# Attention over windows of 64 tokens: keys and queries projected for four tiles at once, the weighted sum between the score halves

## Chip, cores and metric

One Trainium2 chip; the program runs on all 8 cores, each on an eighth of the tokens. The metric is the device time of the slowest core in microseconds (us). Engines: PE (TensorE, matmuls), DVE (VectorE), ACT (ScalarE), POOL (GpSimd), SP (SyncE, which here only issues DMAs).

## The reference

Input: x of 512 batches x 64 tokens x 128 features, 8 heads of 32, float32.

```python
Q = jnp.einsum('bnd,hdk->bhnk', x, W_Q)
K = jnp.einsum('bnd,hdk->bhnk', x, W_K)
V = jnp.einsum('bnd,hdk->bhnk', x, W_V)
scores = jnp.einsum('bhnk,bhmk->bhnm', Q, K) * SCALE
attn = jax.nn.softmax(scores, axis=-1)
ctx = jnp.einsum('bhnm,bhmk->bhnk', attn, V)
ctx = ctx.transpose(0, 2, 1, 3).reshape(x.shape[0], x.shape[1], H * ATT)
return jax.nn.relu(ctx + x @ W_res)
```

## The kernel before

A core has 4096 tokens, as 32 tiles of 128 (two batches each); two tiles are a pair, so there are 16 pairs, q = 0 to 15, and LAST is 15. x comes transposed, features in the partitions. All tensors are float32; a projection is made with three matmuls (`three_products`) of parts in the type fp32r: x and w are each split in a rounded part (`x_hi`, `w_hi`) and the rest (`x_lo`, `w_lo`).

The work goes in steps, s = 0 to 16, and every engine has its own `step(s)`, which writes out by hand what it does in order. In step s, PE makes the scores of pair s in two halves (`first_scores`, `second_scores`, 32 matmuls each of 32 rows), projects keys and queries of pair s+1 (`project_keys`, `project_queries`, six matmuls of 256 columns each), projects values and residual of pair s-1 (`project_vr`, six of 512 columns), and sums the weighted values of pair s-5 (`attend`, 64 matmuls; for pairs in WIDE 32). LAG = 5 is that distance, and a step with s from 5 to 13 begins with `attend(s - LAG)`. Steps 14, 15 and 16 hold the end. `keep_busy` is filler: matmuls of zeros. The second half of the scores waits for the first (`half_scored`).

After the scores, DVE takes the row maxima (`maxima`, L574), subtracts them (`shift`, L583), and turns the result in blocks of 32 x 32 (`turn_blocks`, L598); ACT takes the exponential (`exp`, L490); 16 DMAs of 64 KB per two pairs move the blocks to where the sum needs them (`move_blocks`, L177), ten issued by SP and six by POOL. The last two pairs are turned by PE (`transpose`, L374) and need no DMA. The sum of weights comes out of `attend` as a 33rd column; DVE inverts it (L603) and scales the context (L609), POOL adds the residual (`add_residual`, L261), ACT applies the relu (`finish`, L505; `finish_last`, L510), SP stores. DVE (`round_x`, L637) and POOL (`rest_x`, L244) split x four pairs ahead.

PSUM has eight banks in four pairs: keys and queries (`kq_banks`: keys in one, queries in the other), scores, values and residual (`vr_banks`), context. ACT copies keys and queries out (L456, L460) and values and residual (`copy_vr`, L477, L481). Waits that matter: first scores of pair s wait for `queries_copied` and for `scores_shifted` of pair s-1; `attend(q)` waits for `scaled` of pair q-1, since its banks are read by that; `copy_vr(q)` waits for the sum of pair q-4 on PE and for POOL's `added` of pair q - R_RING, here q-4; `scale_context(q)` waits for `added` of q-4.

Of the kernel before, what the change touches and what calls it, by code (L numbers as in the profile page):

```python
# [7 lines left out]
def build_attention_program(nc: bass.Bass, x_t: bass.AP, w_t: bass.AP, out: bass.AP):  # L8

# [42 lines left out]
    with ctx:  # L52
# [16 lines left out]
        qT = [sb(f"qT{i}", [128, CHUNKS, PAIR]) for i in range(2)]  # L69
        kT = [sb(f"kT{i}", [128, CHUNKS, PAIR]) for i in range(2)]  # L70
# [37 lines left out]
        queries_copied = sem("queries_copied")  # L108
        first_keys_copied = sem("first_keys_copied")
# [72 lines left out]
        def _(sp):  # L182
# [6 lines left out]
            def step(s):  # L189
# [3 lines left out]
                for q in CTX_PAIRS.get(s, []):  # L193
                    if q in SINGLE_STORES:
                        store(2 * q, 2, finished, q + 1)
                    elif q % 2 == 1 and q < LAST:
                        store(2 * q - 2, GT, finished, q + 1)
# [13 lines left out]
            for i in range(O_RING):  # L211
                stores = sum(3 if g == groups - 1 else 2 if 2 * g in SINGLE_STORES else 1
                             for g in range(i, groups, O_RING))
                sp.wait_ge(stored[i], 16 * stores)

        @block.gpsimd
        def _(pool):
# [36 lines left out]
            def add_residual(q):  # L254
                g = q // 2
                i, u = g % O_RING, slice(q % 2 * 2, q % 2 * 2 + 2)
                if q % 2 == 0 and g >= O_RING:

                    pool.wait_ge(stored[i], g // O_RING * 16)
# [17 lines left out]
            rest_x(2)  # L277
            split_vr_weights()
            set_zeros(v_blocks[2:])
            set_ones()  # L280
            rest_x(3)
# [4 lines left out]
        def _(pe):  # L286
# [10 lines left out]
            def project_keys(q):  # L297
# [3 lines left out]
                else:  # L301
                    pe.wait_ge(x_split, q)
                if q == 2:

                    pe.wait_ge(first_keys_copied, 1)
                    pe.wait_ge(queries_copied, 1)
                elif q > 2:
                    pe.wait_ge(queries_copied, q)
# [12 lines left out]

            def score_rows(q, i):

                for c in range(CHUNKS):
                    for u in range(2):
                        for b in range(TB):
                            for j in range(2):
                                g = 2 * j + i
                                rows = slice(ATT * g, ATT * g + ATT)
                                tok = slice(u * TILE + b * N, u * TILE + b * N + N)  # L330
                                last = nc.tensor.matmul(score[j][N * b:N * b + N, u, 2 * c + i, :],  # L331
                                                        qT[q % 2][rows, c, tok], kT[q % 2][rows, c, tok],
# [3 lines left out]
            def first_scores(q):  # L336
                pe.wait_ge(queries_copied, q + 1)
# [11 lines left out]
            def project_vr(q):  # L349
# [4 lines left out]
                elif q == LAST - 1:  # L354
                    pe.wait_ge(queries_copied, PAIRS)
# [336 lines left out]
```

## Time and profile before

| | us |
|---|---|
| median of 3 runs | 107.78 (107.7 to 108.53) |
| execution that was profiled | 108.61 |
| its span, first to last instruction of the slowest core (core 2) | 106.8 |
| spans of the eight cores | 104.7 to 106.8 |
| busy in the span of core 2: PE / DVE / ACT / POOL | 96.7 / 76.9 / 76.9 / 58.3 |
| matmuls, each with a load of its stationary operand | 2338 |

Read it as one execution. Times in rows count from the start of the span of core 2. In a timeline row stand the start, the duration (of a merged group, from its first start to its last end), engine, line, operation, out<-in with shapes, the count, and in brackets the idle time before it with what ended it. Matmuls overlap: each row of a matmul is longer than the distance to the next one's start. In rows of the chain stand start, duration and the work that led to the end, laid end to end. Line numbers are those of the kernel before.

### The profile page before, as it was taken

To read this page: it belongs to the slowest core of one execution; us is meant where nothing else is said; L and a number is where in the kernel's file an instruction comes from. 1 tells how busy PE (TensorE), PEld (TensorE's weight loads), DVE (VectorE), ACT (ScalarE), POOL (GpSimd) and SP (SyncE) were. 2 spreads that over 40 slices of the span, in tenths; PEclk is the share of its full clock that TensorE was granted. 3 is DMA by queue.
4 is the path that set the end of the run, shared out by engine and by line. 5 is a ranking of instruction groups with operands and counts; after the bars stand their busy time and mean duration, and the time that the engine had idled before them with its cause. 6 is when DMAs were issued, how large, how long until landed. Compare 5 with 4: busy or idle time off the path is not lost.

```text
span 106.8 us, 5257 instructions; the slowest of 8 cores (104.7 to 106.8 us)
## 1 busy us (share of the span) xinstructions
PE 96.7 (91%) x2338; PEld 78.5 (73%) x2338; DVE 76.9 (72%) x101; ACT 76.9 (72%) x150; POOL 58.3 (55%) x92
## 2 busy tenths in 40 slices
PE   5998999999999999999999999999999999994600
PEld 2576787977978787878888888887878887783500
DVE  1622998989895979797979797988888752933730
ACT  4103566988988696979697979797979775795240
POOL 7006977392299079706971597339530953417410
PEclk9999999999999999999999999999999999999975
DMA  2869910065244406527462656373635663445624
GB/s 68 233 113 165 351 58 6 0 174 176 49 124 152 110 22 150 174 68 216 124 180 52 206 147 194 78 217 92 187 88 155 157 184 86 135 142 183 209 98 109
DMA packets 10167, 14.50 MB, mean 136 GB/s; under 512 B 2112, under 2 KB 6720, under 8 KB 10016
## 3 DMA queue, kind: packets, MB, share of 16 engines
q1 hardware_dynamic: 8512, 11.15, 37.4%
q0 software_dynamic: 1344, 2.76, 9.6%
q8 instruction: 18, 0.29, 1.4%
q10 hardware_dynamic: 288, 0.26, 1.0%
q14 instruction: 5, 0.04, 0.2%
HBM read 2.62 MB, written 4.19 MB: 64 GB/s over the span
## 4 chain that ended last, share of the span: by engine, by line
PE 89%; DVE 2%; ACT 2%; issue 1%; POOLq 1%
PE kq_banks L294 26%; PE vr_banks L294 21%; PE score_banks L331 19%; PE ctx_banks L397 14%; PE ctx_banks L405 6%; DVE context_sb L609 1%; POOLq L52 1%; PE kq_banks L397 1%; PE score_banks L374 1%; PE kq_banks L374 1%; ACT out_sb L505 1%; ACT out_sb L510 1%; ACT qT L460 1%; DVE inv_sum L603 1%; DVE zeros L653 0%
## 5 line engine op out<-in xcount | busy, mean ns | idle before, releaser
L477 ACT ACTIVATE v_blocks<-vr_banks 64x256 f32<-64x256 f32 x60 | 23.1, 385 | 10.6 <-PE vr_banks L294 9.6
L574 DVE TENSOR_REDUCE row_max<-score_banks 128x16 f32<-128x1024 f32 x16 | 19.6, 1224 | 12.2 <-PE score_banks L331 11.0
L261 POOL TENSOR_TENSOR out_sb<-res_sb,context_sb 128x512 f32<-128x512 f32 x15 | 19.2, 1282 | 15.1 <-DVE context_sb L609 14.4
L244 POOL TENSOR_TENSOR x_lo<-x_in,x_hi 128x256 fp32r<-128x256 f32 x15 | 11.0, 738 | 23.8 <-DVE x_hi L637 17.7
L331 PE MATMUL score_banks<-kT,qT 32*64 32x64 f32 x1024 | 22.2, 223 | 0.7 <-ACT qT L460 0.2
L177 POOL DMA_DIRECT2D probs_t<-probs x42 | 21.0, 506 | 3.3 <-ACT probs L490 3.3
L331 PEld LDWEIGHTS score_banks<-kT,qT 32*64 32x64 f32 x1024 | 17.8, 132 | 5.9 <-ACT qT L460 2.0
L294 PE MATMUL kq_banks<-x_hi,w_lo 128*128 128x256 f32 x60 | 20.4, 341 | 0.0
L397 PEld LDWEIGHTS ctx_banks<-v_blocks,probs_t 128*32 128x32 f32 (+1 forms) x864 | 13.7, 111 | 6.5 <-issue 6.5
L598 DVE STREAM_TRANSPOSE turned<-shifted 128x1024 f32<-128x1024 f32 x14 | 17.4, 1245 | 0.5
L397 PE MATMUL ctx_banks<-v_blocks,probs_t 128*32 128x66 f32 (+1 forms) x864 | 16.1, 222 | 1.8 <-DVE context_sb L609 1.6
L583 DVE TENSOR_TENSOR shifted<-score_banks,row_max 128x1024 f32<-128x1024 f32 x14 | 17.1, 1224 | 0.5
L294 PE MATMUL kq_banks<-x_lo,w_hi 128*128 128x256 f32 x60 | 17.2, 286 | 0.0
L294 PE MATMUL kq_banks<-x_hi,w_hi 128*128 128x256 f32 x60 | 17.1, 286 | 0.0
L490 ACT ACTIVATE probs<-turned 128x1024 f32<-128x1024 f32 x14 | 14.7, 1050 | 0.8 <-DVE turned L598 0.8
L294 PEld LDWEIGHTS kq_banks<-x_hi,w_lo 128*128 128x128 f32 x60 | 11.7, 195 | 2.2 <-DVE w_lo L559 0.3
L460 ACT ACTIVATE qT<-kq_banks 128x512 f32<-128x512 f32 x15 | 9.0, 598 | 4.4 <-PE kq_banks L294 4.3
L294 PE MATMUL vr_banks<-w_lo,x_hi 128*128 128x512 f32 x30 | 12.0, 399 | 0.0
L294 PEld LDWEIGHTS kq_banks<-x_lo,w_hi 128*128 128x128 f32 x60 | 11.7, 195 | 0.2
L294 PE MATMUL vr_banks<-w_hi,x_lo 128*128 128x512 f32 x30 | 11.8, 394 | 0.0
L505 ACT ACTIVATE out_sb<-out_sb 128x512 f32<-128x512 f32 x15 | 9.3, 628 | 3.5 <-POOL out_sb L261 3.5
L294 PE MATMUL vr_banks<-w_hi,x_hi 128*128 128x512 f32 x30 | 11.7, 389 | 0.0
(61 smaller groups left out, 113.1 us busy)
## 6 DMA issues: line engine op xcount, KB each, us to landing
probs_t<-probs SPq DMA_DIRECT2D x70, 64.0 KB, 2.5
probs_t<-probs POOLq DMA_DIRECT2D x42, 64.0 KB, 2.2
out<-out_sb SPq DMA_DIRECT2D x5, 512.0 KB, 4.1
out<-out_sb SPq DMA_DIRECT2D x5, 256.0 KB, 3.0
x_in<-x_t SPq DMA_DIRECT2D x1, 1024.0 KB, 12.4
x_in<-x_t SPq DMA_DIRECT2D x1, 512.0 KB, 9.0
w_in<-w_t SPq DMA_DIRECT2D x2, 128.0 KB, 2.8
x_in<-x_t SPq DMA_DIRECT2D x1, 256.0 KB, 3.4
```

What stands on the lines that cost most here:

```text
L177: eng.dma_start(probs_t[g % P_RING][to:to + BLOCK, n, :, :, :].rearrange("p u hp k -> p (u hp k)"), probs[g % 2][BLOCK * n:BLOCK * n + BLO ...
L244: nc.gpsimd.tensor_tensor(x_lo[:, c], x_in[:, c], x_hi[:, c].bitcast(fp32), ALU.subtract).then_inc(x_split, 1)
L261: nc.gpsimd.tensor_tensor(out_sb[i][:, u, :], res_sb[q % R_RING][:, :, :], context_sb[q % C_RING][:, :, :], ALU.add).then_inc(added, 1)
L294: last = nc.tensor.matmul(psum, stationary, moving, start=(n == 0), stop=(n == 2))
L331: last = nc.tensor.matmul(score[j][N * b:N * b + N, u, 2 * c + i, :], qT[q % 2][rows, c, tok], kT[q % 2][rows, c, tok], start=True, stop=True)
L397: last = nc.tensor.matmul(ctx_of(q)[to, u].rearrange("p (j hp) e -> p j hp e", j=2)[:, :, hp, :], stationary, v_blocks[q % V_RING][:, u, n ...
L477: last = nc.scalar.activation(v_blocks[q % V_RING][64 * j:64 * j + 64, :, b, :, j, 0:ATT], v[:, :, j, :, :], ACT.Copy)
L490: nc.scalar.activation(probs[q // 2 % 2][:, :, u, :].rearrange("p c u k -> p c (u k)"), turned[q % 2][:, :, :], ACT.Exp, scale=SCALE).then ...
L505: nc.scalar.activation(o, o, ACT.Relu).then_inc(finished, 1)
L574: nc.vector.tensor_reduce(out=row_max[q % 2][:, :], in_=score_banks[:, :].rearrange("p (h k) -> p h k", k=N), axis=AX.X, op=ALU.max).then_ ...
L583: last = nc.vector.tensor_tensor(shifted[q % 2][:, :].rearrange("p (kh h k) -> p h kh k", kh=2, h=2 * H), score_banks[:, :].rearrange("p ( ...
L598: nc.vector.transpose(turned[q % 2][:, :, :].rearrange("p c q -> p (c q)"), shifted[q % 2][:, :]).then_inc(turns_made, 1)
```

## The change

- `qT`, `kT` hold 512 tokens in place of 256. Pairs 0 and 1 are projected as before; from then on two pairs (a group) are projected at once into all of `kq_banks`, in matmuls of 512 columns: keys in even steps, queries in odd ones. A step has one such block of six matmuls in place of two of 256 columns. The last group is made in step 13.
- ACT copies 128 x 1024 at once, keys in even steps and queries in odd ones, as the last thing of its step.
- PE's order from step 5 on: first scores, `attend`, second scores, group projection, values. Values of pair 14 move into step 14, those of pair 15 ahead of the second scores.
- DVE inverts and scales behind the shift, ahead of the turn, in place of first in the step.
- Moves are issued 8 by SP and 8 by POOL; POOL issues them ahead of the residual sum. `rest_x` and `round_x` run five pairs ahead. `R_RING` is 5.
- Every store before the last pair's is of 256 KB (some were of 512 KB).
- Pair 15 is summed by 64 queries (in WIDE): 32 matmuls in place of 64.
- The relu of pair 15 is done by DVE in place of ACT.
- The second filler of step 0 is gone; keys of pairs 2 and 3 are projected there. POOL makes the rest of pair 3 ahead of the split of the value weights, and ACT rounds pair 3 ahead of its copies for pair 1.

```diff
-    WIDE = {LAST - 1}
-    SINGLE_STORES = range(LAST - 5, LAST)
-    V_RING, R_RING, C_RING, P_RING, O_RING = 4, 4, 4, 3, 3
-    SP_BLOCKS, POOL_BLOCKS = range(10), range(10, QB * QB)
+    WIDE = {LAST - 1, LAST}
+    V_RING, R_RING, C_RING, P_RING, O_RING = 4, 5, 4, 3, 3
+    SP_BLOCKS, POOL_BLOCKS = range(8), range(8, QB * QB)
...
+        qT = [sb(f"qT{i}", [128, CHUNKS, 2 * PAIR]) for i in range(2)]
+        kT = [sb(f"kT{i}", [128, CHUNKS, 2 * PAIR]) for i in range(2)]
...
+        group_psum = kq_banks[:, :].rearrange("p (c n) -> p c n", c=CHUNKS)
+        def group_columns(g):
+            return slice(2 * g * PAIR, 2 * (g + 1) * PAIR)
+        def query_copies(q):
+            return q + 1 if q < 2 else q // 2 + 2
...
             def step(s):
+                if s % 2 == 0 and s - 1 in DMA_PAIRS:
+                    pool.wait_ge(exped, s)
+                    move_blocks(pool, (s - 1) // 2, POOL_BLOCKS, pool_moved)
                 for q in CTX_PAIRS.get(s, []):
                     if q < LAST:
                         add_residual(q)
-                if s % 2 == 0 and s - 1 in DMA_PAIRS:
-                    pool.wait_ge(exped, s)
-                    move_blocks(pool, (s - 1) // 2, POOL_BLOCKS, pool_moved)
-                if s + 4 < PAIRS:
-                    rest_x(s + 4)
+                if s == 0:
+                    rest_x(4)
+                if s + 5 < PAIRS:
+                    rest_x(s + 5)
...
+            def project_group_keys(g):
+                pe.wait_ge(x_split, 2 * g + 1)
+                if g == 1:
+                    pe.wait_ge(first_keys_copied, 1)
+                    pe.wait_ge(queries_copied, 1)
+                else:
+                    pe.wait_ge(queries_copied, query_copies(2 * g - 1))
+                for c in range(CHUNKS):
+                    last = three_products(group_psum[:, c, :], slice(c * 128, c * 128 + 128), group_columns(g), False)
+                last.then_inc(keys_projected, 1)
+            def project_group_queries(g):
+                pe.wait_ge(group_keys_copied, g)
+                for c in range(CHUNKS):
+                    last = three_products(group_psum[:, c, :], slice(F + c * 128, F + c * 128 + 128),
+                                          group_columns(g), False)
+                last.then_inc(queries_projected, 1)
...
             def step(s):
-                if s < LAG:
+                if s < LAST:
                     first_scores(s)
+                    if s >= LAG:
+                        attend(s - LAG)
                     second_scores(s)
                     if s == 0:
                         keep_busy(3)
-                    project_keys(s + 1)
-                    project_queries(s + 1)
-                    if s == 0:
-                        keep_busy(3)
-                    else:
+                        project_keys(1)
+                        project_queries(1)
+                    if s < LAST - 1:
+                        project_group(s)
+                    if s > 0:
                         project_vr(s - 1)
-                elif s < LAST:
-                    attend(s - LAG)
-                    first_scores(s)
-                    project_keys(s + 1)
-                    second_scores(s)
-                    project_queries(s + 1)
-                    project_vr(s - 1)
-                elif s == LAST:
+                    if s == LAST - 1:
+                        project_vr(s)
+                elif s == LAST:
                     first_scores(s)
-                    project_vr(LAST - 1)
+                    attend(LAST - 5)
+                    project_vr(LAST)
                     attend(LAST - 4)
                     second_scores(s)
-                    project_vr(LAST)
                     transpose(LAST - 1)
...
+            def copy_group_keys(g):
+                act.wait_ge(keys_projected, g + 2)
+                if g >= 2:
+                    act.wait_ge(scored, 2 * g - 2)
+                nc.scalar.activation(kT[g % 2][:, :, :], group_psum, ACT.Copy).then_inc(group_keys_copied, 1)
+            def copy_group_queries(g):
+                act.wait_ge(queries_projected, g + 2)
+                nc.scalar.activation(qT[g % 2][:, :, :], group_psum, ACT.Copy).then_inc(queries_copied, 1)
...
-                for q in CTX_PAIRS.get(s, []):
-                    context(q)
+                if s == LAST:
+                    context(LAST - 5)
+                    context(LAST - 4)
                 maxima(s)
                 shift(s)
+                if LAG <= s < LAST:
+                    context(s - LAG)
                 if s in DMA_PAIRS:
                     turn_blocks(s)
```

## Rows read from the trace of the kernel before

**Rows 1.** Busy time in steps 5 to 14, core 2; with PEclk, DMA share, GB/s.

```profile
30.47:85.53 55.06, 55.06 (x1461) 46.13 (x1460) 46.28 (x58) 46.27 (x89) 34.12 (x51) 1.00 0.51 141
```

**Rows 2.** Chain of waits, one middle step; start, duration, work.

```profile
47.05 1.07 PE ctx_banks L397 x64
48.12 0.62 PE score_banks L331 x32
48.74 0.91 PE kq_banks L294 x6
49.65 0.62 PE score_banks L331 x32
50.27 0.91 PE kq_banks L294 x6
51.18 1.39 PE vr_banks L294 x6
```

**Rows 3.** Chain of waits, an early step and step 15.

```profile
14.29 1.62 PE kq_banks L294 x12
...
87.29 1.59 PE kq_banks L294 x6
```

**Rows 4.** Timeline of DVE in that middle step.

```profile
50.34 1.22 DVE L574 TENSOR_REDUCE row_max<-score_banks 128x16 f32<-128x1024 f32 x1 [0.67 <-PE score_banks L331]
51.59 1.22 DVE L583 TENSOR_TENSOR shifted<-score_banks,row_max 128x1024 f32<-128x1024 f32 x1
52.85 1.25 DVE L598 STREAM_TRANSPOSE turned<-shifted 128x1024 f32<-128x1024 f32 x1
...
54.19 0.25 DVE L603 RECIPROCAL inv_sum<-ctx_banks 128x16 f32<-128x16 f32 x1
54.48 0.69 DVE L609 TENSOR_TENSOR context_sb<-ctx_banks,inv_sum 128x512 f32<-128x512 f32 x1
```

**Rows 5.** Timeline of ACT in a middle step.

```profile
52.60 1.58 ACT L477 ACTIVATE v_blocks<-vr_banks 64x256 f32<-64x256 f32 x4 [0.79 <-PE vr_banks L294]
...
54.69 1.05 ACT L490 ACTIVATE probs<-turned 128x1024 f32<-128x1024 f32 x1
55.63 0.62 ACT L505 ACTIVATE out_sb<-out_sb 128x512 f32<-128x512 f32 x1
56.16 0.59 ACT L456 ACTIVATE kT<-kq_banks 128x512 f32<-128x512 f32 x1
```

**Rows 6.** Timelines of POOL and of SP's queue, middle steps.

```profile
60.76 1.28 POOL L261 TENSOR_TENSOR out_sb<-res_sb,context_sb 128x512 f32<-128x512 f32 x1
61.98 2.96 POOL L177 DMA_DIRECT2D probs_t<-probs  x6
...
50.24 8.75 SPq L177 DMA_DIRECT2D probs_t<-probs  x10
```

**Rows 7.** DMA issues of the page: count, KB each, us to landing.

```profile
probs_t<-probs SPq DMA_DIRECT2D x70, 64.0 KB, 2.5
```

**Rows 8.** Timelines of PE and POOL at the start.

```profile
11.97 0.82 PE L405 MATMUL ctx_banks<-zeros 128*128 128x512 bf16 x3
12.81 1.48 PE L331 MATMUL score_banks<-kT,qT 32*64 32x64 f32 x64
...
8.88 1.41 POOL L244 TENSOR_TENSOR x_lo<-x_in,x_hi 128x256 fp32r<-128x256 f32 x2 [6.05 <-ACT x_hi L464]
```

**Rows 9.** Timelines of PE and DVE near the end.

```profile
98.24 1.16 PE L397 MATMUL ctx_banks<-v_blocks,probs_t 128*64 128x66 f32 x32 [1.59 <-DVE context_sb L609]
...
97.01 0.69 DVE L609 TENSOR_TENSOR context_sb<-kq_banks,inv_sum 128x512 f32<-128x512 f32 x1
```

**Rows 10.** Timelines of DVE and ACT's queue, the last of each.

```profile
101.36 0.20 DVE L617 RECIPROCAL inv_sum<-score_banks 128x8 f32<-128x8 f32 x1
...
102.06 0.42 DVE L632 TENSOR_TENSOR out_sb<-vr_banks,context_sb 128x256 f32<-128x256 f32 x1
...
103.13 0.35 ACTq L549 DMA_DIRECT2D out<-out_sb  x1
```

More of the change, by code:

```diff
@@ L193, in step @@
                 for q in CTX_PAIRS.get(s, []):
-                    if q in SINGLE_STORES:
+                    if q < LAST:
                         store(2 * q, 2, finished, q + 1)
-                    elif q % 2 == 1 and q < LAST:
-                        store(2 * q - 2, GT, finished, q + 1)
             sp.dma_start(w_in[:, 0:F], w_t[:, 0:F]).then_inc(w_loaded[0], 16)
@@ L211, in _ @@
             for i in range(O_RING):
-                stores = sum(3 if g == groups - 1 else 2 if 2 * g in SINGLE_STORES else 1
-                             for g in range(i, groups, O_RING))
+                stores = 2 * len(range(i, groups, O_RING)) + (1 if (groups - 1) % O_RING == i else 0)
                 sp.wait_ge(stored[i], 16 * stores)
@@ L277, in _ @@
             rest_x(2)
+            rest_x(3)
             split_vr_weights()
@@ L320, in project_queries, with project_group @@
                 last.then_inc(queries_projected, 1)
+            def project_group_keys(g):
[14 more added lines that the diff above has]
+                last.then_inc(queries_projected, 1)
+            def project_group(s):
+                if s % 2 == 0:
+                    project_group_keys(s // 2 + 1)
+                else:
+                    project_group_queries(s // 2 + 1)
             def score_rows(q, i):
@@ L329, in score_rows @@
                                 rows = slice(ATT * g, ATT * g + ATT)
-                                tok = slice(u * TILE + b * N, u * TILE + b * N + N)
+                                tok = slice(q % 2 * PAIR + u * TILE + b * N, q % 2 * PAIR + u * TILE + b * N + N)
                                 last = nc.tensor.matmul(score[j][N * b:N * b + N, u, 2 * c + i, :],
-                                                        qT[q % 2][rows, c, tok], kT[q % 2][rows, c, tok],
+                                                        qT[q // 2 % 2][rows, c, tok], kT[q // 2 % 2][rows, c, tok],
                                                         start=True, stop=True)
@@ L453, in copy_keys @@
                 act.wait_ge(keys_projected, q + 1)
-                if q >= 2:
-                    act.wait_ge(scored, q - 1)
-                nc.scalar.activation(kT[q % 2][:, :, :], key_psum(q), ACT.Copy)
+                nc.scalar.activation(kT[0][:, :, columns(q)], key_psum(q), ACT.Copy)
             def copy_queries(q):
                 act.wait_ge(queries_projected, q + 1)
-                nc.scalar.activation(qT[q % 2][:, :, :], query_psum(q), ACT.Copy).then_inc(queries_copied, 1)
+                nc.scalar.activation(qT[0][:, :, columns(q)], query_psum(q), ACT.Copy).then_inc(queries_copied, 1)
+            def copy_group_keys(g):
[6 more added lines that the diff above has]
+                nc.scalar.activation(qT[g % 2][:, :, :], group_psum, ACT.Copy).then_inc(queries_copied, 1)
             def round_x(q):
@@ L505, in finish @@
                 nc.scalar.activation(o, o, ACT.Relu).then_inc(finished, 1)
-            def finish_last(u):
-                o = out_sb[LAST // 2 % O_RING][:, 2 + u, :]
-                act.wait_ge(last_added, u + 1)
-                nc.scalar.activation(o, o, ACT.Relu).then_inc(last_finished, 1)
             def step(s):
@@ L526, in step @@
                         finish(q)
-                if 1 <= s < LAST:
-                    copy_keys(s + 1)
-                    copy_queries(s + 1)
+                if s % 2 == 0 and 2 <= s < LAST - 1:
+                    copy_group_keys(s // 2 + 1)
+                elif s % 2 == 1 and s < LAST - 1:
+                    copy_group_queries(s // 2 + 1)
             a, b = X_LOADS[0]
@@ L536, in _ @@
             round_x(2)
+            round_x(3)
             copy_keys(1)
             copy_queries(1)
-            round_x(3)
+            copy_group_keys(1)
             for s in range(PAIRS):
@@ L545, in _ @@
                 finish(q)
-            for u in range(2):
-                finish_last(u)
             act.wait_ge(last_finished, 2)
@@ L569, in copy_first_keys @@
                 dve.wait_ge(keys_projected, 1)
-                nc.vector.tensor_copy(kT[0][:, :, :], key_psum(0)).then_inc(first_keys_copied, 1)
+                nc.vector.tensor_copy(kT[0][:, :, columns(0)], key_psum(0)).then_inc(first_keys_copied, 1)
             def maxima(q):
```

31 lines of the change are left out of this document (16 added, 15 removed).

## The prediction

> **What bounds the kernel now.** I read the cores first: the slowest, core 2, spans 106.8 us, and its execution took 108.61 us, so 1.8 us lie around the span; the median of the runs is 107.78, 0.83 below that execution. Then the stretch of the ten steps s = 5 to 14 by engine: TensorE (PE) is busy 55.06 of 55.06 us at a granted clock of 1.00, its upper level of 2.4 GHz, DVE and ACT 46.3, POOL 34.1 [rows 1]. So PE sets the pace there, and the chain of waits confirms it: step after step it runs through PE alone. One middle step is the six pieces of [rows 2]: sum of pair s-5 1.07, half the scores 0.62, keys 0.91, half the scores 0.62, queries 0.91, values and residual 1.39; with rounding 5.51 us in all. What PE does is the cost, until something else comes later than PE. At the end the picture changes: there PE stands idle for a while, as told below.
>
> **Projections for four tiles.** Matmuls of 256 columns start 0.12 apart (keys and queries together take 1.62 for twelve in an early step), matmuls of 512 take 1.39 for six [rows 2, 3]. Twelve of 256 stream in 1.43, six of 512 in 1.39: per step the streaming itself gives almost nothing, 0.04. The gain is in the seams: a block of projections behind scores pays about 0.1 on entry and, ahead of scores or sums, about 0.1 on exit. Six matmuls of 512 with both seams are one row, 1.59 [rows 3]. An early step becomes scores + 1.59 + 1.39 in place of 1.62 + 1.39 + scores, so -0.03 for each of steps 1 to 4: -0.1. A middle step had two such blocks and now has one: 1.07 + 2 x 0.62 + 1.59 + 1.39 = 5.29, which is -0.22. Between scores and the sum there is a seam which before doesn't have; its cost lies between 0 and 0.1 (the seam of other kinds), and I take 0, since at that spot PE waits anyway, as follows.
>
> A place where a rule and the trace differ: in back-to-back use, 512-column matmuls here stand 0.23 apart (1.39 for six, at full clock) [rows 1, 2]. The Trainium skill, TensorE: Matmul & The Clock Gate, section "Back-to-back issue gap", gives a sustained 131 ns for N=512 beside an isolated gap of N/2.4 + 2.5 ns. By the first figure a block of six would take 0.8 us and by the second 1.3; the trace stands by the second.
>
> **DVE's new deadline.** DVE's step in before: maxima 50.34, shift 51.59, turn 52.85, then the inverse 54.19 and the scaled context 54.48, 0.69 long [rows 4]. The change puts inverse and scale right behind the shift, and the sum of the next pair on PE between the score halves waits for that scale. Counted from the end of the second score half in the chain (50.27): 0.07 to the maxima, 1.25, 1.26 to the end of the shift, 0.29, 0.69 = 3.56, and 0.02 for the release. PE gets there after 1.59 + 1.39 + 0.62 = 3.60 in the chain's pieces, which begin 0.07 after the first matmul really starts, so 3.53. PE waits 0.05 to 0.1. I take a middle step of 5.36, -0.15. Bounds: -0.22 (no wait, no seam) and -0.05 (0.1 of wait and a seam of its own). The next scores need only the shift: 0.07 + 1.25 + 1.26 = 2.58 against 2.98, met. DVE's whole step is then about 1.25 + 1.26 + 0.29 + 0.69 + 1.25 + 0.2 for rounding x = 4.9 of 5.36; it doesn't become the bound.
>
> **ACT's order.** Per step ACT copies values and residual (2.09 from start to the start of the exponential), exponential 0.94, relu 0.53, then keys and queries [rows 5]. It now makes one copy of 1024 columns in place of two of 512; the exponential is the nearest row for 1024 columns, 1.05 against two of 0.59, so some 0.1 is saved. At an odd step the copy is that of queries: PE ends the block about 4.0 into the step, the copy lasts until 5.1, the scores start at 5.36. Ahead of it ACT is free at 0.11 + 2.09 + 0.94 + 0.53 = 3.7. At even steps keys have nearly a whole step. So the copy is covered with some 0.25 to spare; with that cover gone it costs what it is late, five times.
>
> **POOL and the moves.** A residual sum takes 1.28, six issues 2.96, so 0.49 each [rows 6]. Eight issues take 3.95, and they now stand ahead of the sum of residuals. At an even step POOL starts them when the exponential ends (3.2 into the step), is through at 7.2, adds until 8.5, which is 3.1 into the next, odd step; ACT's relu asks for it there at 3.1. That is met with nothing to spare, but 0.3 later would still be absorbed before the query copy. The deeper residual ring lets ACT's value copy ignore that sum. POOL's work of two steps is 3.95 + 2 x 1.28 + 2 x 0.7 for the rest of x = 7.9 of 10.7. SP, which took 8.75 for ten issues [rows 6], gets 7.0 for eight and one more store issue: looser. The moves in all have three steps until their use, except the last: issued from about 3.3 into step 14 over 6.2, plus 2.5 for landing [rows 7], they are there some 6.6 into step 15, 0.4 after PE could use them, and that is covered by the wait for the shift of pair 15, below. Stores of 256 KB carry the same bytes: nothing.
>
> **Start.** Three filler matmuls at 11.97 stood ahead of the scores at 12.81 [rows 8]; in their place come the six key matmuls of pairs 2 and 3, 1.39 plus an exit. The scores of pair 1 move from 12.81 to about 13.46: +0.65. The rest of x they need comes from POOL, which has pairs 1 and 2 done at 10.29 [rows 8] and pair 3 at 11.0, ahead of 11.97. From there the early steps are met as before.
>
> **The end.** PE's step 15 starts (sum of pair 10, 1.07, and half the scores, 0.62, ahead of the block at 87.29 [rows 3]) at 85.60 in the chain, and the last output is issued at 103.13 [rows 10]: 17.5 us. After: values of pair 15 are ahead of the second score half, values of pair 14 are in step 14, whose length stays 5.36. I lay it out from step 15's start: second scores end 5.0; transposes of pair 14 wait for ACT's value copy of pair 14, which waits for POOL's sum of pair 9 (3.1) and ends 5.3, so 5.3 to 6.2; sum of pair 12 to 7.7, held by the moves; shift of pair 15 on DVE ends 7.95 (it starts behind context 11), so the transposes of pair 15 run 8.0 to 9.0 (0.5 of idle, new); sums of 13, 14, 15 to 10.0, 11.1, 12.2. DVE's last two halves of some 1.1 each [rows 10] and 0.3 to 0.4 each for the relu that comes to it: 15.0. That is 2.5 less than 17.5. Summing pair 15 by 64 queries gives no time: pair 14, summed so, takes 1.16 for 32 matmuls, and 64 narrow ones take 1.07 [rows 2, 9]. The relu on DVE against ACT: 0 within 0.2.
> Of these 2.5 us 1.6 are the idle time before pair 14 [rows 9], though every value that pair 14 needs is there. What fits is the supply of instructions: PE has 2338 pairs of load and matmul, its transfers of instructions come in blocks, and the dense end eats one in little over 3 us. The change takes 119 pairs out (84 of projections, 32 of pair 15, 3 fillers) and puts 0.5 us of idle into that dense part, so I take the pause as gone. Bounds: gone (1.6) or wholly there (0).
>
> **Sum against the profiled execution:** +0.65 - 0.1 - 10 x 0.15 - 2.5 = -3.45. 108.61 becomes 105.2; against the median, 107.78 - 3.45 = 104.3; I say 104.4.
>
> **Rivals.** (1) The pause stays, since the supply is late wherever the end is dense. For it: the releaser named had ended at 97.70, half a us before, so that no engine accounts for the pause [rows 9], and the change makes the end no less dense apart from that gap. Against: fewer instructions between the last transfers. Time: -1.85, 105.9. (2) A middle step loses its gain: the copy of queries is late at odd steps or the sum waits 0.2 for DVE. Then the steps stay at 5.5 and 1.5 is lost: 105.8; with (1) as well, 107.4. (3) Slower: POOL's moves ahead of the residual sum. If its eight issues and the sum end 1.2 later than 3.1 into the odd step, ACT's relu holds the copy of queries, and PE stands 0.9 at each of five odd steps and then again in step 15, 5.4 in all: 109.7 at the median. It decides from 0.3 of lateness; at 0.9 of it, 0.6 per stop, the whole gain is gone. For it: nothing to spare at that hand-over. Against: POOL has 2.7 of 10.7 idle, so no lateness is carried over. (4) A denser PE loses its clock. The rows show 1.00 with PE busy throughout [rows 1], so there is no room to be denser. A clock lower by a fifth in the ten steps would add 0.2 x 53 = 11 us: 115.
> The Trainium skill, TensorE: Matmul & The Clock Gate, Part 1 ("The HAM clock gate"), advises to reckon with 1.95 GHz in place of 2.4 for dense matmuls on all cores. In this case's trace the eight cores do such work at a granted 1.00, so by that rule (4) should already be seen.
>
> **Chances.** Forecast 0.58, (1) 0.17, (2) 0.14, (3) 0.07, (4) 0.01; 0.03 for things between. A change of 1% (1.08 us) is about what a measurement of this kernel can tell. Forecast, (1) and most of (2) are faster: 0.84; the same 0.10 (part of (2) with (1), and (3) at half its price); slower 0.06. The range: below, -0.22 per middle step without a seam gives 103.6, and 103.3 with the relu's 0.2; above, (2) with half of (1), 106.7.
>
> **What would show it.** Middle steps in the chain of 5.29 to 5.40 with one six-fold block in each; a wait of PE's sum for DVE's context of under 0.1; ACT's query copy ending before the value block ends; scores of pair 1 at about 13.5; step 15 starting near 84.7; no idle time in PE before the sum of pair 14; from step 15 to the last issue some 15 us. Wrong would be: an idle time ahead of first scores in even steps released by the copy, relu waits on POOL above 0.5, a middle step of 5.5.

## The result, and the profile after

| | before | changed |
|---|---|---|
| median, us (6 runs each, same chip) | 107.74 (107.48 to 108.53) | 114.78 (113.52 to 116.07) |
| profiled execution | 108.61 | 114.92 |
| spans of the cores | 104.7 to 106.8 | 107.4 to 113.1 |

Two of the six runs of the changed kernel (115.67 and 116.07) fell into a slower state of the chip, and the ratio leaves them out: 1.0586 (95% interval 1.0539 to 1.0633), 6.3 us slower, where 104.4 (103.3 to 106.7) was forecast. The page's head, its busy row, the row of the granted clock and its chain, of the slowest core (core 3):

```profile
span 113.1 us, 4995 instructions; the slowest of 8 cores (107.4 to 113.1 us)
...
PE 97.2 (86%) x2219; PEld 75.4 (67%) x2219; DVE 84.5 (75%) x103; ACT 75.6 (67%) x134; POOL 65.2 (58%) x106
...
PEclk9999999999999999999995999859999999999995
...
q8 instruction: 17, 0.28, 1.0%
...
PE 68%; DVE 22%; issue 6%; ACT 1%
```

PE is busy for 97.2 us, as before (96.7), though it has 119 matmuls less. The clock has two dips, in slices 22 and 27, and 6% of the chain is "issue": PE waited for nothing that the profile shows. Both lie in the middle steps. The chain of waits there, from the second scores of step 9 into step 11; start, duration, work:

```profile
55.65 0.62 PE score_banks L360 x32
56.28 0.90 PE kq_banks L304 x3
57.17 1.76 issue
58.94 1.44 PE kq_banks L304 x3
60.37 2.35 PE vr_banks L304 x6
62.73 0.62 PE score_banks L360 x32
63.35 1.07 PE ctx_banks L426 x64
64.42 0.62 PE score_banks L360 x32
65.04 1.58 PE kq_banks L304 x6
66.62 1.36 PE vr_banks L304 x6
67.98 0.62 PE score_banks L360 x32
...
68.63 1.14 PE ctx_banks L426 x64
69.76 0.27 PE score_banks L360 x8
70.04 2.65 issue
72.69 0.92 PE score_banks L360 x19
73.61 2.71 PE kq_banks L304 x6
```

Read the undisturbed step first, from 62.73 to 67.98: 0.62 + 1.07 + 0.62 + 1.58 + 1.36 = 5.25, the pieces of the forecast, with no wait for DVE. It answers to the middle step of 5.51 in [rows 2]. Then the two pauses, 1.76 and 2.65, one in the middle of a block of keys and one in the middle of the second scores. Neither stands at a wait of the program, and on this core what follows each takes longer: the values 2.35 and not 1.36, the queries 2.71 and not 1.58. The first pause is there on all eight cores (1.5 to 2.0), the second on six (1.8 to 2.9); cores 4 and 6 lack it. The windows show the clock around them. Start and end, length, busy time of PE, weight loads, DVE, ACT, POOL, then granted clock, DMA share, GB/s:

```profile
52.65:57.15 4.50, 4.50 (x137) 3.47 (x136) 4.47 (x6) 4.10 (x8) 4.24 (x8) 1.00 0.84 259
58.90:62.60 3.70, 3.66 (x9) 2.59 (x8) 2.81 (x5) 1.02 (x1) 2.01 (x2) 0.54 0.23 76
62.66:67.91 5.25, 5.25 (x141) 4.25 (x140) 2.73 (x4) 4.63 (x8) 1.72 (x4) 1.00 0.12 24
72.70:77.60 4.90, 4.90 (x36) 3.75 (x35) 3.87 (x5) 1.03 (x1) 0.42 (x1) 0.66 0.23 75
```

The same view of core 2, behind its first pause, which was as long (1.76):

```profile
57.75:61.45 3.70, 3.70 (x105) 2.98 (x104) 2.78 (x5) 2.47 (x5) 2.03 (x2) 1.00 0.23 76
```

Ahead of the first pause the granted clock is 1.00 with PE busy throughout. Behind it the clock is 0.54, nearly the lower level of 1.2 GHz, until 62.60; behind the second the mean is 0.66. So core 3 pays for each pause twice, but that isn't a rule: core 2 kept 1.00 behind the same pause. In all, four of the eight first pauses (cores 0, 3, 4 and 6) and all six second ones are followed by some 3.4 us or more at the lower level. On core 3 step 9 took 8.84 us, step 11 9.72, against some 5.33 for the undisturbed steps (5.25 to 5.36): 3.5 and 4.4 more, of which 1.76 and 2.65 are idle time and the rest, some 3.5 together, clock.

What PE waits for is in the DMA part of the page. Just one packet of instructions (q8) moves in each of the windows 56.4 to 56.7 and 70.2 to 70.4, and none between 61 and 70.2:

```profile
q8 instruction: 1, 0.02, 18.8%
```

```profile
q8 instruction: 1, 0.02, 28.8%
```

The first starts at 56.55 and PE resumes at 58.94; the second at 70.29 and PE resumes at 72.69: 2.4 us both times (2.3 to 3.2 over all cores), and the second starts when PE already stands (70.04). A packet has 16 KB (17 packets carry 0.28 MB). PE has 2219 matmuls and 2219 loads, 4438 instructions. The Trainium skill, Advanced Engine Details and Errata, section "ISA Cache", puts 256 instructions into a line of 16 KB; by that 4438 make 17.3 lines, and the 17 packets of the trace agree.

The places of the pauses show the same. Number PE's instructions on record (loads, matmuls and its few waits) in the order of their starts. The first one behind the two pauses is number 2235 and number 2747, on every core that has them (one less where a record is missing): 512 apart. In the traces of all kernels of this document there are 222 stretches of more than 0.4 us that the profile puts down to "issue", and each of them ends at a number 187 + 256 k, less up to two missing records; so does the pause at the end of the kernel before (4539). These places are the borders of the blocks.

Where the profiled execution of core 3 departs from the forecast, laid out by the first scores of step 5 (S5), those of step 15 (S15) and the last output issue:

| us | forecast | core 3 | core 2 |
|---|---|---|---|
| S5 | 31.1 | 31.54 | 30.31 |
| S5 to S15 | 53.6 | 62.5 | 60.3 |
| S15 to last issue | 15.0 | 15.7 | 15.6 |

### The profile page after: what moved, and what is told of

Read it like the earlier page. It is cut to its first block, busy times and chain, and to the rows that moved or that the text cites. A ratio compares the mean times of both kernels' runs of the same rounds, so it can differ in the third digit from the quotient of the medians.

```text
span 113.1 us, 4995 instructions; the slowest of 8 cores (107.4 to 113.1 us)
## 1 busy us (share of the span) xinstructions
PE 97.2 (86%) x2219; PEld 75.4 (67%) x2219; DVE 84.5 (75%) x103; ACT 75.6 (67%) x134; POOL 65.2 (58%) x106
## 4 chain that ended last, share of the span: by engine, by line
PE 68%; DVE 22%; issue 6%; ACT 1%
PE kq_banks L304 18%; PE vr_banks L304 16%; PE score_banks L360 15%; PE ctx_banks L426 12%; DVE row_max L603 5%; DVE x_hi L671 5%; DVE shifted L612 4%; PE ctx_banks L434 3%; DVE turned L627 2%; DVE context_sb L638 1%; PE kq_banks L426 1%; DVE shifted L618 1%; PE score_banks L403 1%; PE score_banks L426 1%; DVE context_sb L651 1%
## 5 line engine op out<-in xcount | busy, mean ns | idle before, releaser
L188 POOL DMA_DIRECT2D probs_t<-probs x56 | 27.8, 503 | 11.1 <-ACT probs L524 10.9
L360 PE MATMUL score_banks<-kT,qT 32*64 32x64 f32 x1024 | 23.1, 225 | 4.6 <-issue 2.7
L360 PEld LDWEIGHTS score_banks<-kT,qT 32*64 32x64 f32 x1024 | 18.4, 134 | 12.5 <-issue 6.2
L627 DVE STREAM_TRANSPOSE turned<-shifted 128x1024 f32<-128x1024 f32 x14 | 17.3, 1238 | 0.2
L304 PE MATMUL kq_banks<-x_hi,w_lo 128*128 128x512 f32 (+1 forms) x32 | 14.6, 458 | 2.7 <-issue 1.8
L493 ACT ACTIVATE qT<-kq_banks 128x1024 f32<-128x1024 f32 x7 | 7.2, 1026 | 9.2 <-PE kq_banks L304 9.2
L304 PE MATMUL kq_banks<-x_lo,w_hi 128*128 128x512 f32 (+1 forms) x32 | 12.9, 404 | 0.0
L304 PE MATMUL kq_banks<-x_hi,w_hi 128*128 128x512 f32 (+1 forms) x32 | 12.7, 396 | 0.0
L671 DVE CAST x_hi<-x_in 128x256 fp32r<-128x256 f32 x12 | 11.1, 934 | 0.0
L489 ACT ACTIVATE kT<-kq_banks 128x1024 f32<-128x1024 f32 x7 | 7.2, 1027 | 4.4 <-PE kq_banks L304 4.4
```

The lines of the kernel that those rows point to most:

```text
L188: eng.dma_start(probs_t[g % P_RING][to:to + BLOCK, n, :, :, :].rearrange("p u hp k -> p (u hp k)"), probs[g % 2][BLOCK * n:BLOCK * n + BLO ...
L304: last = nc.tensor.matmul(psum, stationary, moving, start=(n == 0), stop=(n == 2))
L627: nc.vector.transpose(turned[q % 2][:, :, :].rearrange("p c q -> p (c q)"), shifted[q % 2][:, :]).then_inc(turns_made, 1)
L671: nc.vector.tensor_copy(x_hi[:, columns(q)], x_in[:, columns(q)]).then_inc(more_x_rounded, 1)
```

## The experiments

Each is the changed kernel or the kernel before with an edit. Ratios are to the kernel before, timed on the same chip. **T** below is the theory that PE's instruction supply sets the pauses.

**The order of steps 5 to 14 taken back; all else of the change stays.**

```diff
+                if LAG <= s < LAST - 1:
+                    attend(s - LAG)
+                    first_scores(s)
+                    project_group(s)
+                    second_scores(s)
+                    project_vr(s - 1)
...
-                maxima(s)
-                shift(s)
                 if LAG <= s < LAST:
                     context(s - LAG)
+                maxima(s)
+                shift(s)
```

> The changed kernel with the order of PE's step taken back (sum of pair s-5, first scores, the group block, second scores, values) and DVE's context ahead of the maxima again; the group projection of 512 columns stays. Supply theory (PE's instructions come in blocks of 256, and the run first scores, sum, second scores eats 256 in 2.3 us while the moves hold the DMA engines): the longest dense run is now 192 instructions, so the idle times of 1.8 and 2.1 to 2.9 us in steps 9 and 11 go, or shrink under 0.5; steps of 5.5 us, since there are two blocks with both seams; total 107.5 to 109.5. Rival (the casts of x on DVE that end only with POOL's sum are the cause, by making everything behind them late): the two idle times without a named releaser stay and the total stays above 112.

109.45 us, ratio 1.0121 (1.0054 to 1.0188). No pause without a releaser in the middle steps, which take 5.60 and 5.75 in turn. PE waits at most 0.21 there, for the shift, in every second step. Core 3's chain runs through DVE from 41.9 to 50.2, and so twice more (53.3 to 61.5 and 64.6 to 72.9); of its pieces:

```profile
44.42 1.25 DVE turned L633
45.67 1.20 DVE x_hi L677
...
48.93 1.23 DVE shifted L618
50.16 0.14 issue
```

By the ratios, 5.0 of the 6.3 us hang on the order. That these steps are longer than the 5.51 of before comes in part from DVE, which has a rounding copy of 1.2 in its way in every second step and is busy for 10.4 of 11.4 us from 50.3 to 61.7.

**Moves split 10 and 6, as before.**

```diff
-    SP_BLOCKS, POOL_BLOCKS = range(8), range(8, QB * QB)
+    SP_BLOCKS, POOL_BLOCKS = range(10), range(10, QB * QB)
```

> The changed kernel with 10 moves issued by SP and 6 by POOL. Supply theory in the form that a faster burst of moves delays the blocks of instructions: the burst takes 8.5 us in place of 6 at a lower DMA share, a block gets through earlier, and the pauses shrink by a third or more: 111 to 113.5. Supply theory in the form that only the dense order counts: pauses stay, 114 to 115. POOL's sum in even steps starts 1 us earlier, so the long cast of step 7 (2.0 us) gets shorter or moves out of the way: -0.5 at most. Rival (split is the whole cause): back to 108 or less.

114.12, ratio 1.0558 (1.0485 to 1.0631). The first pause stays on all cores (1.4 to 2.3), the second on seven (1.9 to 2.7). PE's wait of 0.7 for the shift in step 8 is gone, but every core has a pause of 0.6 to 2.0 at a border near the end.

**POOL's residual sum ahead of its moves, as before.**

```diff
                 for q in CTX_PAIRS.get(s, []):
                     if q < LAST:
                         add_residual(q)
+                if s % 2 == 0 and s - 1 in DMA_PAIRS:
+                    pool.wait_ge(exped, s)
+                    move_blocks(pool, (s - 1) // 2, POOL_BLOCKS, pool_moved)
```

> The changed kernel with POOL's residual sum ahead of its moves again. Port theory (a rounding copy of x on DVE that meets a sum on POOL ends only when that has ended): no copy above 0.6 us is left in steps 5 to 10 (before the edit 2.0, 1.5 and 1.8 to 2.0), and PE's wait of 0.7 + 0.2 for the shift in step 8 is gone: -0.9. Supply theory says that the two pauses without releaser stay: 113 to 114.2 in all. Rival (the casts carry most of the loss): below 111.

116.06, ratio 1.0756 (1.0683 to 1.0829): a miss, too low by 2. DVE's rounding copies shrink (from 2.0 at most to 1.0) and PE's wait for the shift in step 8 goes, but there are more pauses (0.6 to 1.9, in three or four places), and at the end the sum of pair 12 waits 2 to 3.1, on most cores for the moves. POOL's order was not the fault.

**The same instructions at other places: 56 fillers of 73 columns for 8 of 512.** 48 more matmuls with their loads put 96 instructions ahead of everything, for nearly the same time.

```diff
-            keep_busy(8)
+            for _ in range(56):
+                nc.tensor.matmul(ctx_banks[:, 0:73], zeros[:, 0:128], zeros[:, 0:73], start=True, stop=True)
```

> The changed kernel with its first eight filler matmuls of 512 columns in 56 of 73: 96 more instructions of PE ahead of everything, in the same time. Supply theory: every border between blocks comes 96 instructions earlier in the program, so the pause now in the group block of step 9 (some 268 instructions into the step) comes, if it comes, some 172 in, inside the sum; that of step 11 (some 212 in) some 116 in, in the sum too; total within 3 us of the changed kernel either way, as the borders meet the moves otherwise. Rival (a semaphore or a buffer at that place of the program): the pauses stay between the same instructions and the time stays at 114.8 within 0.7.

118.75, ratio 1.0988 (1.0892 to 1.1084): the pauses moved, as T wants, but there are more of them, and the time is 4 above the change where within 3 was expected. Chain of core 2:

```profile
39.79 1.04 issue
...
46.24 1.79 issue
...
53.42 1.40 issue
...
60.06 2.52 issue
```

Now the pauses fall in steps 6, 7, 8 and 9: three among the second scores and the last in the sum, each some 13 matmuls earlier in its step than the one before. Behind most of them the clock stays at 1.00: on core 0, with four pauses of 0.8 to 1.9, its mean over the span is 0.995, and the kernel is the slowest here. A wait of the program or an instruction that is slow by itself would have stayed at its place.

**Half the moves left out from the fourth group on** (the sums of pairs 6 and later then use old blocks).

```diff
...
+        def few(blocks, g):
+            return blocks if g < P_RING else blocks[:len(blocks) // 2]
...
-            for i in blocks:
+            for i in few(blocks, g):
```

> The changed kernel with half of the moves left out from the fourth group on (8 of 16 DMAs of 64 KB, 4 per engine, for pairs 6 to 15; the others' blocks keep old weights, so the weighted sums of these pairs are not the reference's). The order on PE, and with it the dense run, stays. Supply theory with the DMA burst as the second half of the cause: the bursts at steps 8 and 10 last 3 us in place of 6, a block of instructions gets on the queues 2 to 3 us earlier, and the idle times of step 9 and 11 (1.8 and 2.1 to 2.9) shrink below 1 or vanish: 108 to 111. If the dense order alone were enough: both stay, 113.5 to 115 (POOL's sum then also no longer meets the cast of step 7: -0.9).

112.33, ratio 1.0393 (1.0334 to 1.0452). The first pause remains on all cores, the second on seven; core 2's chain:

```profile
55.59 1.22 issue
...
66.35 1.79 issue
```

They are shorter on most cores (1.76 and 2.13 on the same core of the change), so the burst of moves may lengthen them; the whole burst isn't needed for them.

**The kernel before, with 64 more instructions in its first filler.**

```diff
-            keep_busy(8)
+            for _ in range(40):
+                nc.tensor.matmul(ctx_banks[:, 0:102], zeros[:, 0:128], zeros[:, 0:102], start=True, stop=True)
```

> The kernel before with its first eight filler matmuls of 512 columns in 40 of 102: 64 more instructions of PE ahead of everything, in the same time. Supply theory: the border between blocks that now lies ahead of the sum of pair 14 comes into the middle of the sum of pair 13, with the one ahead of it more than 5 us earlier, so the idle time of 0.8 to 1.7 before pair 14 goes: 106.2 to 107.2, and no new one above 0.5. Rival (something that PE waits for there by semaphore): the idle time stays at its place and the time within 0.4 of the kernel before.

108.58, ratio 1.0034 (1.0001 to 1.0067). The place was hit: the pause that stood ahead of the sum of pair 14 [rows 9] now splits the sum of pair 13 in its middle, 64 instructions earlier (core 6's chain):

```profile
95.36 0.67 PE kq_banks L397 x32
96.03 1.84 issue
97.87 0.67 PE kq_banks L397 x32
```

The time was not: the next border, 256 instructions on, now falls ahead of the end and brings a second pause of 0.45 to 2.1 in the sum of pair 15.

**The kernel before with the new order alone.** No projection of groups, no new split; `R_RING` is 5, since DVE's context needs it.

```diff
-                    attend(s - LAG)
                     first_scores(s)
-                    project_keys(s + 1)
+                    attend(s - LAG)
                     second_scores(s)
+                    project_keys(s + 1)
                     project_queries(s + 1)
```

> The kernel before with only the order of the middle steps changed: first scores, sum, second scores, then keys and queries by pairs of tiles as before, values; DVE's context behind the shift; R_RING 5. Supply theory: the dense run of 256 instructions is there, so pauses of 1 to 3 us without releaser come in one to three steps, near the moves; slower than the kernel before by 2 to 6 us: 110 to 114. Rival (the projection for four tiles, its copies or the split of moves make the loss): within 1 us of the kernel before, or faster by 1 to 2 us, as two seams per step go.

117.53, ratio 1.0892 (1.0829 to 1.0955). Core 3's chain has the same pauses, at other places:

```profile
43.29 1.59 issue
...
50.23 1.48 issue
...
56.87 2.15 issue
```

The order alone makes the whole loss, and more than the whole. The change is 3% faster than this kernel; how much of that its other edits win is not shown, as the borders lie elsewhere in the steps, and where they lie moved the time by as much (118.75 against 114.78).

**Two mixtures on the kernel before.** Pair 15 by 64 queries with 44 fillers of 93 columns; then the same with the change's order of steps 14 and 15 and `R_RING` 5.

```diff
-    WIDE = {LAST - 1}
+    WIDE = {LAST - 1, LAST}
```

> The kernel before with pair 15 summed by 64 queries (32 matmuls in place of 64) and the first eight fillers in 44 of 93 columns. The nearest border between blocks of instructions then lies 200 instructions from the end, in the middle of the sum of pair 13, with 64 instructions less behind it. Supply theory: the pause there is that of the shifted kernel before (1.3 to 1.8) or less, but the second one near the end (0.5 to 2.1, inside the sum of pair 15) goes: 106.2 to 107.5. Rival (the sum of pair 15 isn't bound by the count of instructions; the pause at the end is a matter of the stores): as the kernel before, 107.7 to 108.5.

108.88, ratio 1.0101 (1.0070 to 1.0131): a miss; pauses of 0.9 to 1.4 remained at the end of four cores.

```diff
+                    if s == LAST - 1:
+                        project_vr(s)
...
+                    attend(LAST - 5)
+                    project_vr(LAST)
```

> As the other one, with the end of the changed kernel besides: values of pair 14 in step 14, those of pair 15 ahead of the second scores, R_RING 5. Steps 5 to 13 stay those of the kernel before. The prediction's layout of the end gives 12.2 us from the first scores of step 15 to the end of the last sum, but step 14 is 1.4 longer, so that only the pause and the waits can differ: 106.5 to 107.5. It puts 0.5 us of idle time ahead of the transposes of pair 15; if the supply uses it, the pause in the sum of pair 13 is under 0.8. Rival: the changed end costs by itself, 108.5 or more.

108.27, ratio 1.0054 (1.0031 to 1.0077): a miss too. The pauses are down to 0.6 at most, but PE waits 0.6 to 0.8 for the shift ahead of the transposes of pair 15.

**The change with a thinner dense stretch.** Half of the sum's matmuls are left out for pairs 1 to 9, and five fillers take about their time; 202 instructions stand between two projection blocks in place of 256. All waits, moves and other engines' work stay.

```diff
+                thin = 1 <= q <= LAST - 6
+                for _ in range(5 if thin else 0):
+                    nc.tensor.matmul(ctx_banks[:, 264:512], zeros[:, 0:128], zeros[:, 0:248], start=True, stop=True)
...
-                        for n in range(0, QB, 2 if q in WIDE else 1):
+                        for n in range(0, QB // 2 if thin else QB, 2 if q in WIDE else 1):
```

> The changed kernel with half of the matmuls of the sum left out for pairs 1 to 9 (those for 64 of the 128 queries of a tile, so the output lacks these) and, in their place, five filler matmuls of 248 columns, about the same time on PE in 10 instructions in place of 64. Order, copies, moves, buffers and waits stay as they are; the dense run of first scores, sum and second scores has 202 instructions in place of 256. Supply theory: no pause of 1 us or more without releaser in steps 6 to 14, and PE's clock stays at 0.98 or more: 108.5 to 111. Rival (the place of the sum between the halves, with its wait for DVE, or the moves' burst makes the pauses by itself): they stay in steps 9 and 11, 113.5 to 115.

111.33, ratio 1.0311 (1.0279 to 1.0344), and no pause of 0.3 or more on any core between 30 and 92 us; there the clock is 1.00 on all of them, and over the span their mean clocks are 0.978 to 0.994 (0.949 to 0.979 in the change). A step of core 5:

```profile
60.65 0.62 PE score_banks L360 x32
61.28 0.69 PE ctx_banks L420 x5
61.97 1.05 PE ctx_banks L429 x32
63.02 0.62 PE score_banks L360 x32
63.64 1.59 PE kq_banks L304 x6
65.23 1.38 PE vr_banks L304 x6
```

All its middle steps take 5.95. Thirty-two matmuls of the sum still take 1.05, as 64 did, so the fillers add 0.62 (5.95 less 5.33) to each of nine steps, about 5.6 us. Without that work the kernel would be near 105.8; that is an estimate, and no kernel here has both the full sum and no pauses. The edit does two things at once: fewer instructions in the dense stretch, and blocks that last longer (6.1 to 8.6 us from border to border between 38 and 71 us on core 3, where the undisturbed ones of the change last 5.0 to 5.9).

**The same with POOL's sum first.**

```diff
                     if q < LAST:
                         add_residual(q)
+                if s % 2 == 0 and s - 1 in DMA_PAIRS:
+                    pool.wait_ge(exped, s)
+                    move_blocks(pool, (s - 1) // 2, POOL_BLOCKS, pool_moved)
```

> The same with POOL's residual sum ahead of its moves. Port theory: the long casts and PE's wait of 0.7 + 0.2 for the shift in step 8 go too, 0.9 to 1.8 less than the kernel of the same name without this edit: 107.5 to 109.5; steps 6 to 13 of 5.3 to 5.4 us throughout. If it stays at the time of the other one, the casts cost nothing on the path.

115.15, ratio 1.0676 (1.0617 to 1.0735): a miss by 6. The steps are 5.95 again; the loss stands at the end, in core 2's timeline:

```profile
99.17 1.11 PE L429 MATMUL ctx_banks<-v_blocks,probs_t 128*32 128x66 f32 x32 [3.13 <-DMA probs_t<-probs]
```

POOL's moves of the last group queue behind a residual sum that waits for a context. The change's order on POOL is needed.

No version ran faster than the kernel before.

## Why the prediction was wrong

**The step that failed: the middle step.** It was priced as PE's work, plus seams, plus a wait for DVE: 5.36, ten times, 53.6 in all. The ten steps took 62.5 on core 3 and 60.3 on core 2. The work and the wait are right (5.25 to 5.36 where nothing else happens, core 3; PE's sum waits for the context by 0.07 to 0.2). What is missing is the supply of instructions. The forecast named it, but looked for it only at the end ("the dense end eats one in little over 3 us") and took it as gone, counting matmuls over the whole kernel. At the end it was nearly gone (0.3 or less at the last border on seven cores, 0.86 on core 0); it came in the middle. The new order alone makes the pauses (117.53), the old order removes them from the middle (109.45), a thinner stretch in the same order removes them too (111.33 with 5.6 of extra work), and more instructions ahead move them (118.75; and by exactly 64 in the kernel before).

**How the order does it, as far as the traces show.** To pass a border without a pause, PE needs the packet of the next block to have started some 2.4 us before. So two things count: how long a block lasts, and how late after its first instruction the next packet starts.

The first pause has a short block. Two score halves around the sum are 128 matmuls with their loads, 256 instructions, in 0.62 + 1.07 + 0.62 = 2.3 us, with no projection between. A step of the change has 283 of the numbered instructions, so a border lies 27 earlier in each step, and only in step 9 does a block coincide with that stretch: on core 3 number 1979 starts at 53.88, with the first scores, and PE has eaten the block by 57.17, after 3.3 us. The next packet starts at 56.55, 2.67 after the border, and is too late. But a short block isn't enough: before, the sum and one half are 192 instructions in 1.69, with the keys behind them 256 take 3.1 [rows 2], and core 3 has such a block of 3.0 us from 74.60. Its packet starts at 74.59, and nothing waits.

The second pause has no short block. Number 2491 starts at 64.69, in the second scores of step 10, and PE gets to the end of that block at 70.04, after 5.35, no faster than elsewhere. But the packet starts only at 70.29, 5.6 after the border, though the core's DMA engines did nothing for the first 2.3 us of it (core 3; the share is the last but one):

```profile
64.69:67.00 2.31, 2.31 (x34) 1.90 (x26) 1.86 (x2) 2.06 (x4) 0.81 (x2) 1.00 0.00 0
```

On core 4 the packet of the same border starts 1.3 after it, on core 6 0.8, and neither has the pause. Such late packets come with the order. Between 30 and 85 us the latest starts 2.4 after its border in the kernel before, 2.3 with the order taken back, but 5.9 in the change and 4.9 with the order alone; with the thinned sum one of all starts 4.2 late, in a block of 8.6 us, and the others within 2.0. So the order makes packets late, and that is shown; how it does is not.

**The size.** On core 3 step 9 lost 3.5 and step 11 4.4. Of the 8.9 by which its ten steps exceed the forecast, 7.9 are these two. None of the rivals had it: (1) is this mechanism, but kept at the end and with its idle time alone. The 115 of rival (4) is near the measured time by chance: it stands for a clock lower by a fifth over all ten steps, and the mean clock of core 3 was 0.957.

**The lower clock** was not expected at all. Rival (4) asked whether a denser PE loses its clock; it doesn't, the dense stretch has 1.00. What fell was the clock behind some pauses, and on core 3, behind both, it cost nearly as much as they did: 3.5 beside 4.4.

**DVE's step and the rounding copy.** The 0.2 for rounding x doesn't hold where the copy meets POOL's sum. DVE's copies, POOL's residual sum and PE's wait of core 3:

```profile
43.79 1.96 DVE L671 CAST x_hi<-x_in 128x256 fp32r<-128x256 f32 x1
```

```profile
40.35 3.93 POOL L188 DMA_DIRECT2D probs_t<-probs  x8 [0.65 <-ACT probs L524]
44.29 1.29 POOL L269 TENSOR_TENSOR out_sb<-res_sb,context_sb 128x512 f32<-128x512 f32 x1
```

```profile
L671 DVE CAST x_hi<-x_in 128x256 fp32r<-128x256 f32 x12 | 11.1, 934 | 0.0
```

```profile
48.28 0.69 PE L360 MATMUL score_banks<-kT,qT 32*64 32x64 f32 x32 [0.72 <-DVE shifted L612]
```

The copy ends at 45.75, 0.17 after POOL's sum, and the twelve copies take 0.93 each in the mean. As POOL's eight issues stand ahead of its sum, the sum slid under the copy. PE then waits 0.72 for the shift and 0.2 for the context in step 8. All cores have that wait; it costs 0.8 once, so DVE did become the bound in one step, against the forecast. With the thinned sum, whose steps are 5.95, copies of up to 1.4 us (core 1) brought PE no such wait.

**ACT's order, POOL's moves and rival (3).** Right: no first scores wait for a copy of queries, and the relu's waits on POOL don't reach PE.

**Start.** Core 2 came as forecast: 4.96 from the first scores to those of pair 1 against 4.33, +0.63 for +0.65. Core 3 did not: the key block of pairs 2 and 3 waits for the rest of x, and the scores of pair 2 for a shift that stands behind two long rounding copies.

```profile
11.98 0.50 PE L304 MATMUL kq_banks<-x_hi,w_lo 128*128 128x512 f32 x1 [0.90 <-POOL x_lo L252]
...
12.66 3.31 DVE L671 CAST x_hi<-x_in 128x256 fp32r<-128x256 f32 x2
...
18.51 1.47 PE L360 MATMUL score_banks<-kT,qT 32*64 32x64 f32 x64 [0.52 <-DVE shifted L612]
```

On core 3 the 256 KB of x that hold these pairs landed 7.8 us after their issue, on core 2 3.7. The forecast took one core's landing for all; before, fillers stood at that place and needed nothing.

**The end.** 15.6 to 15.7 against 15.0, and 17.5 before: the layout was right, with the three last sums 1.0 to 1.5 apart where 1.1 was forecast, PE idle for 0.64 (core 2) and 0.36 (core 3) ahead of the transposes where 0.5 was, and 3.1 from the end of the last sum to the last issue on core 2 against 2.8.

Summing by 64 queries gave no time, as said: 1.11 for 32 matmuls.

**What stays open.** What makes a packet late. On core 3 one starts at 60.47 and the next at 70.29, 9.8 us later, when PE had run dry; in between PE took some 500 instructions (six value matmuls, step 10, and 104 matmuls of step 11, each with a load), close to two blocks. On core 6, which has no second pause, packets start at 59.5, 64.1, 69.3 and 74.3. The moves run in part of that time, but half of them changed little, and core 3's packet was late before they began. Nor do the runs show why the clock falls behind one pause and not behind another of the same length.

## What to carry to other kernels

Count instructions along PE's order, not only columns. In this kernel a block of 256 of them (128 matmuls with loads) had to last 2.4 us plus the time by which the next packet starts late: at most 2.4 with long projections between the short matmuls, up to 5.9 with the short ones gathered. A block that doesn't stops PE for 1 to 3 us, and sometimes its clock falls for some 3 more. So an edit that gathers the short matmuls is priced by this first, at every step and not only at the end; and a pause that the profile calls "issue" can be tested by adding instructions ahead of it. Where an engine's work is moved, look at which operation of its neighbour it now meets.

## What the runs showed of the hardware that was not expected

- Instructions come in packets of 16 KB; on core 3 PE resumed 2.4 us after a packet's start both times, over all cores of the change 2.3 to 3.2. All 222 "issue" pauses above 0.4 us end at places a multiple of 256 instructions apart. Adding 64 instructions at the head moved a pause by exactly 64.
- After a pause of 1.76 us the granted clock of core 3 was 0.54 for 3.7 us, though PE was busy for 3.66 of them; after one as long on core 2 it was 1.00.
- A rounding copy of 256 columns on DVE, 0.25 by itself, took 1.96 when POOL's sum of two SBUF operands met it. The Trainium skill, GPSIMD Engine Reference, section "Key points", says that GpSimd shares its SBUF interfaces with VectorE, with contention where VectorE's instruction is in a 2-port mode or has two SBUF inputs. The trace shows contention; the copy has one input, and the trace doesn't show its mode.
- In a sum with 32-column stationary operands, half of the matmuls (32 in 1.05 us) took as long as all (64 in 1.07).
